# One fused transformer kernel: a filled row table and resident weights in one feed-forward stage, and a new order in two attentions

## The chip, the cores and the metric

One core of a Trainium2 chip runs the whole program. The metric is the device time of one execution in microseconds. Below, TensorE, VectorE, ScalarE, GpSimd and SyncE are the five engines; the profile calls them PE, DVE, ACT, POOL and SP. SP does no arithmetic here: it issues DMAs.

## The reference

Four layers, each an attention and a feed-forward with residual sums, over 32 sequences of 128 tokens of width 128. The three sub-layers that the change touches:

```python
# layer 1 feed-forward (the second layer): 8 experts, one per token
xr = x @ wg_red.T                                   # 128 -> 16
wg_unit = wg / jnp.maximum(jnp.linalg.norm(wg, axis=1, keepdims=True), EPS)
gates = jax.nn.softmax(xr @ wg_unit.T, axis=1)
indices_s, scores = jnp.argmax(gates, axis=1), jnp.max(gates, axis=1)
for e in range(E):
    mask = (indices_s == e).astype(x.dtype)[:, None]
    h = jax.nn.gelu(x @ w1[e] + b1[e], approximate=False)   # 128 -> 512
    out = out + mask * (h @ w2[e] + b2[e])                  # 512 -> 128
return out * scores[:, None]
...
# layers 2 and 3 attention: 16 heads of 8, keys and values from ctx_1024
scores = jnp.einsum('bhxe,bhye->bhxy', Q, K) * scale
attn = jax.nn.softmax(scores, axis=-1)
return jnp.einsum('bhxy,bhye->bhxe', attn, V)...reshape(B, Lx, H * hs) @ Wo + bo
```

Layer 3's attention also normalises queries and keys. Every sub-layer is `x = x + f(layernorm(x), ...)`.

## The kernel before

The program is nine stages, one function each, and each is a block in which all engines start together and at whose end they meet: the input (`phase_input`), then attention and feed-forward of layers 0 to 3. `X` (the residual stream) and `XNT` (its normalised transpose, the input of the next sub-layer) stay in on-chip memory from stage to stage. Each engine has its own instruction queue, written out in program order; engines hand over by semaphores.

**`phase_l1_xattn`** (317 to 773 us) is layer 1's attention. In it SP has no instruction.

**`phase_l1_ffn`** (773 to 1010 us) is layer 1's feed-forward. It sorts the tokens by expert, in two groups of 16 sequences, and works on tiles of 128 rows that each belong to one expert: 23 tiles a group (`TILES`), 46 in all (`ALL`). Its parts in time:

- *Prologue.* GpSimd makes tables of constants (`const_i`, by iota) and fills `pad`, the block of empty rows. VectorE casts the constants, scales the gate's rows (`wg`), and TensorE folds the two gate matrices into one, `router`, and forms the logits of 32 sequences. Then TensorE turns the 32 normalised sequences back to rows (ScalarE stores them in `xn`, each row of 129 words: 128 values and its number), while VectorE finds each token's best expert (`mask`). A matmul with a triangular matrix (`upto`) counts ranks (L1477), and from them VectorE works out the `place` of each row.
- *Row sends.* GpSimd sends each sequence's 128 rows to `expert_rows`, a table in DRAM, by an indirect DMA (`send`, L1417). Where an expert's rows don't fill the last tile, empty rows from `pad` are sent behind them (`send_pad`, L1422, 8 for a group); tiles without an expert are filled by one plain DMA of SP.
- *Tile loop.* For each tile n SP loads the expert's first weight into `w_slot` (4 of them, 258 KB; the expert's number is read into a register) and the tile's rows into `x_slot` (6 of them, 64.5 KB; issued once tile n - 6 has been scattered). TensorE turns the rows (L1483), multiplies up (L1490) and, two tiles later, down (L1499); ScalarE copies the turned rows (L1541) and takes the gelu (L1547); VectorE adds the bias into `y_slot` (`out`, L1663; it reads the expert's number as well); GpSimd scatters `y_slot` to `expert_out` in token order by the numbers in the rows (`send_out`, L1428). In the same queue of GpSimd stand the 8 pads and 16 row sends of the second group, six pads before the first output, then two of these sends a tile.
- *Tail of a group.* SP brings 4 sequences at a time back (`y_back`); VectorE multiplies by the gate's score, adds to `X` (L1673) and takes mean and variance (`sums`); GpSimd takes the root (L1435); VectorE normalises four at once (L1691); TensorE and ScalarE turn the result into `XNT`. The first group's tail runs in the tile loop, a quarter every third tile; the second's stands behind it.

**`phase_narrow`** is the attention of layers 2 (`kind == 2`, 1010 to 1284 us) and 3 (`kind == 3`, 1510 to 1804 us). A unit is one sequence. Its 16 heads are worked in four quads. `run_ticks` writes each engine's instructions from a list of stages, each with a lag: in each tick the engine runs its list from front to back for units that far behind. So the position in a list is the order in an engine's queue. For a quad: TensorE forms `scores` into a bank; VectorE's `row_max` takes the negative maximum of each head's row; ScalarE's `exp` writes `prob`, four instructions of one head each; TensorE's `turn_prob` transposes them into a bank, `copy_prob` copies that to `probT` (quads 0 and 2 on ScalarE, 1 and 3 on VectorE); TensorE's `values` multiplies with the values and with ones, for the sums. The lag of the transposes is one unit, that of the values two. Then the heads are normalised on VectorE, projected (`project_out`) and added to `X` (`residual`), and the sequence's layer norm follows (`normalise`, with GpSimd's root). GpSimd adds the output bias to `X` ahead of the residual (`add_bias`), and in `kind == 3` also prepares masked keys and the queries' root. TensorE's list before, for instance:

```python
(scores, S), (values(0), S + 2), (turn_prob(1), S + 1),
(turn_norm, NT), (values(1), S + 2), (turn_prob(2), S + 1)] +
front + [(values(2), S + 2), (turn_prob(3), S + 1), (values(3), S + 2), (project_out, S + 3),
         (project_v, S), (turn_prob(0), S)]
```

`front` is the projection of queries and keys (`kind == 2`) or their transposes and the projection (`kind == 3`).

## Time and profile before

| | us |
|---|---|
| runs, median of 3 (lowest, highest) | 2019.71 (2017.9, 2023.91) |
| the profiled execution, its own time | 2020.09 |
| its span, first to last instruction | 2018.3 |
| `phase_l1_xattn` | 317 to 773 |
| `phase_l1_ffn` | 773 to 1010 |
| `phase_narrow`, `kind == 2` | 1010 to 1284 |
| `phase_narrow`, `kind == 3` | 1510 to 1804 |
| busy: PE, DVE, ACT, POOL | 1670.0, 1276.7, 1074.2, 977.1 |

Times of the trace count from the span's first instruction. A busy share over the whole span mixes nine stages, each with a limit of its own; the stretches have to be read one by one. The mean granted clock of TensorE in this execution is 0.941 of its full 2.4 GHz.

### The profile page before, as it was taken

How to read it: one execution, taken by the hardware profiler on the slowest of the kernel's cores; microseconds unless marked ns; L12 is line 12 of the kernel's file. 1: busy time of each engine (PE TensorE's matmuls, PEld its weight loads, DVE VectorE, ACT ScalarE, POOL GpSimd, SP SyncE). 2: the span in 40 equal slices, each digit the busy share in tenths (PEclk: the TensorE clock that was granted, in tenths of full speed). 3: DMA queues.
4: the chain of work that ended last, by engine and by line, in shares of the span. 5: the costliest groups of instructions: out<-in, count | busy, mean ns of one | idle time of the engine just before them, and what ended most of it. 6: DMA issues, size and time to landing. Idle time of an engine off the chain costs nothing. (4 is left out here: it accounts for less than half of the span.)

```text
span 2018.3 us, 48726 instructions
## 1 busy us (share of the span) xinstructions
PE 1670.0 (83%) x14781; PEld 1328.9 (66%) x14781; DVE 1276.7 (63%) x3732; ACT 1074.2 (53%) x3606; POOL 977.1 (48%) x1165
## 2 busy tenths in 40 slices
PE   5688467999999996278378888899976888878999
PEld 4455346888888885267355665678864555547888
DVE  3488786666666662102448888576655889976555
ACT  1466114666676672145267777334436777753443
POOL 5488543333333331664266666233349999912220
PEclk9999999999999996599679999799987999998999
DMA  6233110000000000356200000000000000000000
GB/s 257 64 90 90 30 51 12 2 0 0 0 0 0 0 0 19 82 151 178 58 11 10 8 9 8 1 1 1 1 9 16 18 16 14 11 6 1 13 13 19
DMA packets 66472, 64.11 MB, mean 32 GB/s; under 512 B 9920, under 2 KB 51792, under 8 KB 65968
## 3 DMA queue, kind: packets, MB, share of 16 engines
q1 hardware_dynamic: 63344, 56.40, 9.7%
q0 software_dynamic: 3008, 6.19, 0.9%
q8 instruction: 66, 1.08, 0.2%
q14 instruction: 54, 0.44, 0.1%
HBM read 53.28 MB, written 9.27 MB: 31 GB/s over the span
## 5 line engine op out<-in xcount | busy, mean ns | idle before, releaser
L1256 ACT ACTIVATE a_prob<-bank,a_neg_max 128x128 f32<-128x128 f32 x1024 | 292.6, 421 | 35.8 <-DVE a_neg_max L1035 35.5
L875 ACT ACTIVATE a_prob<-bank,a_neg_max 128x128 f32<-128x128 f32 x512 | 180.7, 379 | 125.9 <-DVE a_neg_max L799 125.9
L1171 PE MATMUL bank<-ident,a_prob 128*128 128x128 f32 x1024 | 167.9, 288 | 70.1 <-DVE a_probT L1042 60.9
L1035 DVE TENSOR_REDUCE a_neg_max<-bank 128x4 f32<-128x512 f32 x256 | 164.2, 684 | 69.9 <-PE bank L1161 69.9
L855 POOL TENSOR_TENSOR a_prob<-a_prob,a_rden 128x512 f32<-128x512 f32 x128 | 130.5, 1039 | 126.5 <-DVE a_rden L837 126.4
L1171 PEld LDWEIGHTS bank<-ident,a_prob 128*128 128x128 f32 x1024 | 112.5, 144 | 119.8 <-ACT a_prob L1256 73.9
L1004 POOL TENSOR_TENSOR a_qk_rstd<-a_qk_var,minus_half 128x32 f32<-128x32 f32 x32 | 174.0, 5438 | 18.4 <-DVE a_normed L1074 17.4
L172 POOL TENSOR_TENSOR a_ln_rstd<-a_ln_var,minus_half 128x1 f32<-128x1 f32 x96 | 53.2, 554 | 224.3 <-DVE a_ln_var L167 224.3
L1953 DVE TENSOR_TENSOR mlp_wact<-mlp_act,mlp_choice 128x512 f32<-128x512 f32 x128 | 88.6, 692 | 93.3 <-PE bank L1762 92.4
L799 DVE TENSOR_REDUCE a_neg_max<-bank 128x4 f32<-128x512 f32 x128 | 82.5, 687 | 102.4 <-PE bank L714 99.1
L1796 ACT ACTIVATE mlp_sil<-bank 128x512 f32<-128x512 f32 x128 | 76.5, 598 | 120.9 <-DVE mlp_act L1946 87.7
L1266 ACT ACTIVATE a_probT<-bank 128x512 f32<-128x512 f32 x128 | 82.3, 643 | 106.4 <-PE bank L1171 106.4
L1773 PE MATMUL bank<-g_down,mlp_wactT 128*128 128x128 f32 x1024 | 136.3, 276 | 0.9
L1773 PEld LDWEIGHTS bank<-g_down,mlp_wactT 128*128 128x128 f32 x1024 | 124.3, 192 | 4.7 <-issue 4.7
L1802 ACT ACTIVATE mlp_wactT<-bank 128x512 f32<-128x512 f32 x128 | 76.4, 597 | 72.6 <-PE bank L1762 72.6
L1946 DVE TENSOR_TENSOR mlp_act<-bank,mlp_sil 128x512 f32<-128x512 f32 x128 | 88.2, 690 | 41.5 <-PE bank L1744 28.3
L875 ACT ACTIVATION_READ_ACCUMULATOR a_prob<-bank,a_neg_max 128x1 f32 x512 | 112.1, 219 | 0.0
L1826 POOL TENSOR_SCALAR mlp_x_high<-XNT 128x128 fp32r<-128x128 f32 x64 | 38.4, 600 | 151.1 <-PE bank L1744 151.1
L1042 DVE COPY a_probT<-bank 128x512 f32<-128x512 f32 x128 | 87.7, 686 | 32.4 <-PE bank L1171 32.4
L1663 DVE TENSOR_TENSOR mlp_y_slot<-bank,f_b 128x128 f32<-128x128 f32 x46 | 13.4, 292 | 133.4 <-PE bank L1499 131.4
L181 DVE TENSOR_SCALAR a_ln_xn<-X,a_ln_mean_var,a_ln_rstd 128x128 f32 (+1 forms) x96 | 77.4, 806 | 20.0 <-POOL a_ln_rstd L172 18.4
L1189 PE MATMUL bank<-a_probT,a_vals 128*32 128x128 f32 x2048 | 82.9, 280 | 3.0 <-DVE a_headsT L1050 3.0
(380 smaller groups left out, 4640.2 us busy)
## 6 DMA issues: line engine op xcount, KB each, us to landing
mlp_w_slot<-in_f_w1b SPq DMA_DIRECT2D x46, 258.0 KB, 3.0
...
mlp_x_slot<-expert_rows SPq DMA_DIRECT2D x46, 64.5 KB, 2.4
...
```

The source lines that it names most:

```text
L799: V.tensor_reduce(neg_max[:, odd, :], sc, AX.X, ALU.max, negate=True).then_inc(s["maxed"], 1)
L855: nc.gpsimd.tensor_tensor(p3, p3, bcast_last(rden[:, odd, :], P), ALU.mult) \
L875: ins = nc.scalar.activation(prob[:, h, odd, i * P:(i + 1) * P], R.bank[2 + odd][:, i * P:(i + 1) * P], ACT.Exp, bias=neg_max[:, odd, i:i ...
L1004: T2(qk_rstd[:, d, :], qk_var[:, d, :], R.minus_half[:, 0:32], ALU.pow).then_inc(s["qk_rstd"], 1)
L1035: V.tensor_reduce(neg_max[:, q, :], sc, AX.X, ALU.max, negate=True).then_inc(s["maxed"], 1)
L1042: V.tensor_copy(probT[:, d, q, :], R.bank[TURN_BANK][:, :]).then_inc(s["ptc_dve"], 1)
L1171: mm = T.transpose(R.bank[TURN_BANK][:, i * P:(i + 1) * P], prob[:, d, q, i * P:(i + 1) * P], R.ident[:, :])
L1189: mm = T.matmul(R.bank[VALUE_BANK][32 * q:32 * q + 32, what * P:(what + 1) * P], stationary, probT[:, d, q, i * P:(i + 1) * P], start=i == ...
L1256: ins = nc.scalar.activation(prob[:, d, q, i * P:(i + 1) * P], R.bank[2 + q][:, i * P:(i + 1) * P], ACT.Exp, bias=neg_max[:, q, i:i + 1])
L1773: mm = T.matmul(R.bank[6][:, 0:D], wactT[:, g, i * P:(i + 1) * P], W["down"][:, c, :], start=c == 0, stop=c == 7)
L1946: V.tensor_tensor(act_t[:, k % AHEAD, :], R.bank[2 + g][:, :], sil[:, g, :], ALU.mult) \
L1953: V.tensor_tensor(wact[:, g, :].rearrange("p (e i) -> p e i", i=I), act_t[:, k % AHEAD, :].rearrange("p (e i) -> p e i", i=I), bcast_last( ...
```

## The change

*In `phase_l1_xattn`* SP gets a block that fills the whole of `expert_rows`, now made when the program is built: 286 x 128 rows with zeros, and each row with the number of a spare place in `expert_out`, which has grown by as many rows. GpSimd makes the zeros and numbers.

*In `phase_l1_ffn`* the pads, their places and their sends are gone; GpSimd's `pow` for the gate comes ahead of its iotas; VectorE's cast of the constants comes behind the logits' maximum; TensorE's transposes to rows are split, eight sequences each at two places ahead of the logits and the other 16 behind them, and ScalarE's stores go with them. All eight first weights are loaded once (`w1`), and VectorE copies the expert's into `w_slot`, four tiles ahead, where SP loaded it from DRAM. GpSimd sends one sequence of the second group ahead of each of the first 16 outputs. The first group's tail is worked one sequence at a time, from tile 29 on (`add_back`), and the statistics have two buffers, so that in the second group's tail the next sums come ahead of a normalisation.

*In `phase_narrow`* the bias is added on TensorE, as a matmul of one row of ones with the bias ahead of the output projection into the same bank; and the lists of VectorE, ScalarE and TensorE have a new order.

```diff
@@ phase_l1_xattn
+            @block.sync
+            def _(sp):
+                n = Sorted.PER
+                sp.wait_ge(s["blank"], 2)
+                tiles = [(t, min(t + n, Sorted.ALL_ROWS)) for t in range(0, Sorted.ALL_ROWS, n)]
+                for t0, t1 in tiles:
+                    sp.dma_start(R.expert_rows[t0:t1, :, 0:P].rearrange("t p d -> p t d"), bcast_mid(zeros[:, :], t1 - t0)) \
+                        .then_inc(s["blanked"], 16)
+                    sp.dma_start(R.expert_rows[t0:t1, :, P:P + 1].rearrange("t p d -> p t d"),
+                                 spare_no[:, t0:t1].bitcast(F32).unsqueeze(2), allow_slow_non_contiguous=True) \
+                        .then_inc(s["blanked"], 16)
+                sp.wait_ge(s["blanked"], 32 * len(tiles))
...
@@ phase_narrow
-                    run_ticks(pool, B, 1, [(add_bias, 0), root, (split_qk, 0)])
+                    run_ticks(pool, B, 1, [root, (split_qk, 0)])
...
-                        (row_max(0, 1, 2), S), (copy_prob(1), S + 1), (row_max(3), S), (evac_v, S + 1),
+                        (row_max(0, 1), S), (copy_prob(1), S + 1), (row_max(2, 3), S), (evac_v, S + 1),
                         (residual, S + 4), (normalise, NT - 1), (copy_prob(3), S + 1), (normalise_heads, S + 2)])
...
-                    T.matmul(y_out, headsT[:, d, :], W["o"][:, :], start=True, stop=True).then_inc(s["y"], 1)
+                    T.matmul(y_out, R.ones[0:1, :], W["bo"][0:1, :], start=True, stop=False)
+                    T.matmul(y_out, headsT[:, d, :], W["o"][:, :], start=False, stop=True).then_inc(s["y"], 1)
...
-                    (turn_norm, NT), (values(1), S + 2), (turn_prob(2), S + 1)] +
-                    front + [(values(2), S + 2), (turn_prob(3), S + 1), (values(3), S + 2), (project_out, S + 3),
-                             (project_v, S), (turn_prob(0), S)])
+                    (turn_norm, NT), (values(1), S + 2), (turn_prob(2), S + 1), (values(2), S + 2)] +
+                    front + [(turn_prob(3), S + 1), (values(3), S + 2), (project_out, S + 3), (project_v, S),
+                             (turn_prob(0), S)])
...
-                        (exp(0, 1), S), (store, NT), (exp(2), S), (copy_prob(2), S + 1), (exp(3), S),
+                        (exp(0, 1), S), (store, NT), (copy_prob(2), S + 1), (exp(2, 3), S),
                         (copy_prob(0), S), (evac_q_k, Q)])
...
@@ phase_l1_ffn, SP
+                for e in range(E):
+                    sp.dma_start(w1[:, e, :], A["f1_w1b"][e, :, :]).then_inc(s_w1, 16)
                 sp.wait_ge(s_tables, 1)
                 for n in range(ALL):
                     g, t = n // TILES, n % TILES
-                    if n >= W_SLOTS:
-                        sp.wait_ge(s_gelu, n - W_SLOTS + 1)
-                    e = sp.value_load(expert_i[0:1, n:n + 1], min_val=0, max_val=E - 1)
-                    sp.dma_start(w_slot[:, n % W_SLOTS, :], A["f1_w1b"][bass.ds(e, 1), :, :]
-                                 .rearrange("a p n -> p (a n)")).then_inc(s_w[n % W_SLOTS], 16)
-                    if n == 0:
-                        sp.wait_ge(s_dummy, 16)
                     if t == 0:
-                        sp.wait_ge(s_rows[g], 16 * (N + E))
+                        sp.wait_ge(s_rows[g], 16 * N)
...
@@ phase_l1_ffn, GpSimd
-                later = [(send_pad, E + k) for k in range(E)] + [(send, N + b) for b in range(N)]
                 for n in range(ALL):
-                    for fn, at in later[(0 if n == 0 else 6 + 2 * (n - 1)):6 + 2 * n]:
-                        fn(at)
-                    if n in tail_norm:
-                        root(tail_norm[n])
+
+                    if n < N:
+                        send(N + n)
+                    if n in tail_root:
+                        root(tail_root[n])
                     send_out(n)
...
@@ phase_l1_ffn, VectorE
-                dve.wait_ge(s_pool, 7)
-                link(V.tensor_copy(const[:, :], const_i[:, :]))
...
                 link(V.tensor_tensor(lg[:, :, :], logits, bcast_last(best[:, :], E), ALU.subtract))
+                dve.wait_ge(s_pool, 7)
+                link(V.tensor_copy(const[:, :], const_i[:, :]))
...
+                def weights_of(n):
+                    e = expert_of[n] = dve.value_load(expert_i[0:1, n:n + 1], min_val=0, max_val=E - 1)
+                    if n == 0:
+                        dve.wait_ge(s_w1, 16 * E)
+                    wait(dve, s_gelu, n - W_SLOTS + 1)
+                    V.tensor_copy(w_slot[:, n % W_SLOTS, :], w1[:, bass.ds(e, 1), :].rearrange("p a n -> p (a n)")) \
+                        .then_inc(s_w, 1)
...
                 for n in range(ALL):
                     out(n)
-                    if n in tail_sums:
-                        sums(tail_sums[n])
+                    if n + W_SLOTS < ALL:
+                        weights_of(n + W_SLOTS)
                     if n in tail_norm:
                         normalise(tail_norm[n])
+                    if 0 <= n - TAIL < N:
+                        add_back((n - TAIL) // PB, (n - TAIL) % PB)
...
                 for q in range(PARTS):
                     sums(PARTS + q)
-                    normalise(PARTS + q)
+                    if q:
+                        normalise(PARTS + q - 1)
+                normalise(2 * PARTS - 1)
```

`add_back` does for one sequence what `sums` does for four: the multiply and add into `X`, the two statistics instructions, and behind the fourth sequence the variance.

GpSimd's queue in `phase_l1_ffn`, from the first row send on, before (`place_i` and `pad_i` hold the row numbers):

```order
L1417 DMA expert_rows<-mlp_xn,mlp_place_i 36608x129 x16
L1422 DMA expert_rows<-mlp_pad,mlp_pad_i 36608x129 x14
L1428 DMA expert_out<-mlp_y_slot,mlp_x_slot 7936x128
L1422 DMA expert_rows<-mlp_pad,mlp_pad_i 36608x129 x2
L1428 DMA expert_out<-mlp_y_slot,mlp_x_slot 7936x128
L1417 DMA expert_rows<-mlp_xn,mlp_place_i 36608x129 x2
```

The same place after:

```order
L1424 DMA expert_rows<-mlp_xn,mlp_place_i 36608x129 x17
L1430 DMA expert_out<-mlp_y_slot,mlp_x_slot 40704x128
L1424 DMA expert_rows<-mlp_xn,mlp_place_i 36608x129
L1430 DMA expert_out<-mlp_y_slot,mlp_x_slot 40704x128
L1424 DMA expert_rows<-mlp_xn,mlp_place_i 36608x129
```

The 14 pads between the 16 row sends and the first output are gone, and one row send stands before each output instead of two.

ScalarE's queue in `phase_narrow`, `kind == 2`, one unit (the exponentials are a quad's four heads each; L197 stores the turned layer norm, L1266 is `copy_prob`), before:

```order
L1256 ACTIVATE a_prob<-bank,a_neg_max 128x128 x8
L197 ACTIVATE XNT<-bank 128x128
L1256 ACTIVATE a_prob<-bank,a_neg_max 128x128 x4
L1266 ACTIVATE a_probT<-bank 128x512
L1256 ACTIVATE a_prob<-bank,a_neg_max 128x128 x4
L1266 ACTIVATE a_probT<-bank 128x512
L1228 ACTIVATE a_q_k<-bank,a_scaled_q 128x128
L1230 ACTIVATE a_q_k<-bank,l_bqk 128x128
```

and after:

```order
L1284 ACTIVATE a_prob<-bank,a_neg_max 128x128 x8
L197 ACTIVATE XNT<-bank 128x128
L1294 ACTIVATE a_probT<-bank 128x512
L1284 ACTIVATE a_prob<-bank,a_neg_max 128x128 x8
L1294 ACTIVATE a_probT<-bank 128x512
L1256 ACTIVATE a_q_k<-bank,a_scaled_q 128x128
L1258 ACTIVATE a_q_k<-bank,l_bqk 128x128
```

The first copy has moved ahead of quad 2's four exponentials.

VectorE's queue in the same unit, before:

```order
L1035 TENSOR_REDUCE a_neg_max<-bank 128x4 x3
L1042 COPY a_probT<-bank 128x512
L1035 TENSOR_REDUCE a_neg_max<-bank 128x4
L1026 TENSOR_TENSOR a_vals<-bank,l_bv 128x16x8
L1059 TENSOR_TENSOR X<-bank,X 128x128
```

and after:

```order
L1063 TENSOR_REDUCE a_neg_max<-bank 128x4 x2
L1070 COPY a_probT<-bank 128x512
L1063 TENSOR_REDUCE a_neg_max<-bank 128x4 x2
L1054 TENSOR_TENSOR a_vals<-bank,l_bv 128x16x8
L1086 TENSOR_TENSOR X<-bank,X 128x128
```

The copy of quad 1 has moved ahead of quad 2's maximum; the rest of the unit stands as it was.

## Rows read from the trace of the kernel before

**Rows 1.** Table of stretches: us; PE, PEld, DVE, ACT, POOL busy; PEclk, DMA share, GB/s

```profile
317.00:773.00 456.00, 444.03 (x4322) 389.67 (x4322) 284.40 (x782) 306.33 (x1284) 147.72 (x161) 0.99 0.00 0
844.00:978.00 134.00, 108.96 (x798) 98.86 (x798) 27.92 (x114) 62.67 (x234) 68.56 (x72) 0.93 0.58 153
```

**Rows 2.** Timeline, prologue of `phase_l1_ffn`: start, us busy, instruction [idle before <-releaser]

```profile
774.66 3.29 POOL L1409 MEMSET mlp_pad<- 128x3840 f32 x1
...
774.71 3.35 DVE L1573 CAST mlp_const<-mlp_const_i 128x179 f32<-128x179 int32 x1 [2.50 <-POOL mlp_const_i L1405]
...
781.04 13.82 PE L1468 MATMUL bank<-mlp_router,XNT 128*128 128x8 f32 x64 [0.33 <-DVE mlp_router L1582]
...
798.50 0.60 DVE L1596 TENSOR_TENSOR mlp_mask<-mlp_gate,mlp_best 128x256 f32<-128x256 f32 x1
...
803.19 0.60 PE L1477 MATMUL bank<-mlp_mask,upto 128*128 128x256 f32 x2
```

**Rows 3.** Timeline, the end of the row sends and the first tile

```profile
809.97 1.23 POOL L1417 DMA_INDIRECT expert_rows<-mlp_xn,mlp_place_i  x1 [30.72 <-DVE mlp_pad_i L1626]
...
839.28 0.96 POOL L1422 DMA_INDIRECT expert_rows<-mlp_pad,mlp_pad_i  x1 [0.30 <-issue]
...
842.36 0.33 SPq L1390 DMA_DIRECT2D mlp_x_slot<-expert_rows  x1
...
844.38 0.45 PE L1483 MATMUL bank<-ident,mlp_x_slot 128*128 128x128 f32 x1 [40.16 <-DMA mlp_x_slot<-expert_rows]
...
853.21 0.29 DVE L1663 TENSOR_TENSOR mlp_y_slot<-bank,f_b 128x128 f32<-128x128 f32 x1 [38.24 <-PE bank L1499]
```

**Rows 4.** Line 1483: what TensorE waits for, us and times

```profile
  DMA mlp_x_slot<-expert_rows: 66.7, 21
```

**Rows 5.** Timeline, one unit of `phase_narrow`, `kind == 2`

```profile
1129.45 0.51 PE L1161 MATMUL bank<-a_k_masked_high,a_q_high 32*128 32x512 f32 x4
...
1131.26 2.17 ACT L1256 ACTIVATE a_prob<-bank,a_neg_max 128x128 f32<-128x128 f32 x8 [0.58 <-DVE a_neg_max L1035]
...
1134.42 0.69 ACT L1266 ACTIVATE a_probT<-bank 128x512 f32<-128x512 f32 x1
...
1135.17 0.66 PE L1171 MATMUL bank<-ident,a_prob 128*128 128x128 f32 x4
...
1135.86 0.69 DVE L1042 COPY a_probT<-bank 128x512 f32<-128x512 f32 x1 [0.54 <-PE bank L1171]
...
1137.41 0.50 PE L1161 MATMUL bank<-a_k_masked_high,a_q_high 32*128 32x512 f32 x4
```

**Rows 6.** Timeline, `phase_narrow`, `kind == 3`

```profile
1649.76 1.27 POOL L1009 TENSOR_TENSOR a_k_masked<-a_kT,head_of_quad 128x512 f32<-128x512 f32 x1
...
1649.88 1.24 DVE L181 TENSOR_SCALAR a_ln_xn<-X,a_ln_mean_var,a_ln_rstd 128x128 f32 x1
```

**Rows 7.** DMA issues: count, KB each, median us from issue to landing

```profile
expert_rows<-mlp_pad SPq DMA_DIRECT2D x1, 903.0 KB, 6.9
expert_out<-mlp_y_slot,mlp_x_slot POOLq DMA_INDIRECT x46, 2.8
```

**Rows 8.** Timeline, last output and tail of `phase_l1_ffn`

```profile
977.25 0.29 DVE L1663 TENSOR_TENSOR mlp_y_slot<-bank,f_b 128x128 f32<-128x128 f32 x1 [1.00 <-PE bank L1499]
...
983.23 1.14 DVE L1673 SCALAR_TENSOR_TENSOR X<-mlp_y_back,mlp_score,X 128x128 f32<-128x128 f32 x4 [5.68 <-DMA mlp_y_back<-expert_out]
...
988.09 1.13 DVE L1673 SCALAR_TENSOR_TENSOR X<-mlp_y_back,mlp_score,X 128x128 f32<-128x128 f32 x4
```

**Rows 9.** Timeline, group-zero tail work inside the tile loop

```profile
945.01 1.28 DVE L1691 TENSOR_SCALAR mlp_normed<-X,mlp_mean_var,mlp_rstd 128x128 f32<-128x128 f32 x4 [0.22 <-POOL mlp_rstd L1435]
...
945.17 1.09 POOL L1428 DMA_INDIRECT expert_out<-mlp_y_slot,mlp_x_slot  x1 [0.20 <-issue]
...
952.18 0.29 DVE L1663 TENSOR_TENSOR mlp_y_slot<-bank,f_b 128x128 f32<-128x128 f32 x1 [0.65 <-issue]
```

**Rows 10.** Line view, VectorE: busy us, mean ns | idle us before

```profile
L1592 DVE TENSOR_SCALAR mlp_gate<-mlp_gate 128x256 f32<-128x256 f32 x1 | 0.3, 295 | 0.0
```

193 lines of the change are left out of this document (105 added, 88 removed).

## The prediction

> **What bounds the kernel now.** I read the table of stretches first, since a share of the whole span says little about nine stages with different limits. Two of its rows matter [rows 1]. In the third attention stage (`phase_l1_xattn`, 317 to 773 us) the DMA share is 0.00: the queues have nothing to do for 456 us. In the tile loop of `phase_l1_ffn` (844 to 978 us) TensorE is busy 109 of 134 us and the DMA engines 0.58 of the time, so no engine is full there, and something waits.
>
> Then the timeline, stretch by stretch.
>
> Prologue of `phase_l1_ffn` [rows 2]: VectorE's first instruction is the cast of the constants; it starts with GpSimd's memset of `pad` (3.29 us) and ends with it, 3.35 us for 179 columns, so the logits start only at 781.04. They take 13.8 us; behind them stand 32 transposes, and the matmul that counts ranks starts at 803.19 although its mask was complete at 799.1 (798.50 plus 0.60).
>
> Rows sent out [rows 3]: GpSimd issues 16 row scatters and 8 pad scatters, the first at 809.97, the 24th at 839.28, one each (839.28 - 809.97) / 23 = 1.27 us. SP then issues the first `x_slot` at 842.36 and TensorE's first turn follows at 844.38. Nothing else ends this wait.
>
> Tile loop [rows 4]: before 21 of the 46 turns TensorE waits for `x_slot`, 66.7 us in all: a slot, not an engine, is late.
>
> Narrow attention, `kind == 2` [rows 5]: scores at 1129.45 and again at 1137.41, a period of 7.96 us. The path through it: scores to the first exponential 1.81; exponentials 0 and 1 2.17; exponential 2, then `copy_prob(2)` from 1134.42; `turn_prob(3)` at 1135.17; `values(3)`, both projections and `turn_prob(0)` 2.24 until the next scores. VectorE stands idle 0.54 before its `copy_prob(3)`, so it isn't the bound.
>
> Narrow attention, `kind == 3` [rows 6]: VectorE waits for nothing ahead of the normalisation, and one of 128 columns takes 1.24 us beside GpSimd's `k_masked`.
>
> **The change, part by part.**
>
> *Fill: 0 us.* 34 DMAs from SP write 286 x 128 = 36,608 rows of 512 B and as many row numbers of 4 B. It is hidden by the 456 us without DMA [rows 1], and SP has nothing else in that stage; uncovered it would cost its whole length. The nearest row: 14 x 128 = 1,792 pad rows of 516 B landed in 6.9 us [rows 7], 3.85 ns each, so the 512-byte part is 141 us at most. No row shows a scattered 4-byte write. Bounds: nothing below, since the other write of the same row goes out anyway; above, the price of a 516-byte row, another 141 us. I take the upper one, 282 us, which fits. GpSimd's memset and iota come before its first need. What would make it late is rival one.
>
> *Prologue: -6.3 us.* Memset and cast leave the head of the chain: VectorE starts near 773.9 instead of 778.1 (774.71 plus 3.35, and issue). Eight transposes now stand ahead of the chain and eight within it, at about 0.22 us each (13.82 us for 64 passes of the logits is 0.216): 0.4 us of the first eight are exposed, 1.4 of the second. The logits then start near 778.6, 2.4 earlier, and so does the mask, at 796.7. The 16 transposes left behind the logits (3.5 us at 0.216, 4 with the waits for ScalarE's copies) end by 796.4, so the ranks start at 796.8: 803.2 - 796.8 = 6.4, of which I take 6.3. The cast moves under the wait for ScalarE's exponential; nothing waits for it.
>
> *Eight pad scatters less ahead of group zero: 8 x 1.27 = -10.1 us.* The first turn comes at 844.4 - 6.3 - 10.1 = 828.0.
>
> *Tile loop: -18.4 us.* Before: from the first turn to the last output 977.25 - 844.38 = 132.9 [rows 3, 8]. After, in three parts. (a) GpSimd has one row scatter and one output scatter for each of tiles 0 to 15: 2.54 us a tile instead of 3.8 with two row or pad scatters. First output and its scatter 9.1 after the first turn (853.21 + 0.29 - 844.38 [rows 3]), 15 x 2.54 = 38.1 more, and turn 21, which needs the slot of tile 15, about 5.6 later (landing 2.8 [rows 7], SP's issue 0.8, an estimate, load 2.0 from SP's issue to the first turn [rows 3]): 53 us. (b) Tiles 22 to 28 and 42 to 45: the ring of six `x_slot`s. A slot is held for its load (2.0), two periods T plus 2.1 on the engines, 0.6 to the scatter, landing 2.8 and SP's 0.8 (the middle ones estimated from the timeline): 6 T = 2 T + 8.3, T = 2.07. Without the weight DMA in SP's queue and on the DMA engines, the rest of the wait goes. 11 x 2.07 = 22.8. (c) Tiles 29 to 41 carry on VectorE an output of 0.29, a register load that shows as 0.65 of idle time [rows 9] of which 0.5 stays exposed, a weight copy, one `add_back` (three small instructions, the first 0.29 a piece in a run of four [rows 8]; 0.8 with links) and a quarter of a normalisation (1.28 for four [rows 9]) with its variance, 0.4. The weight copy is unknown: no 128x516 copy within SBUF is in the trace. The nearest row, 256 columns from SBUF to SBUF, took 0.295 [rows 10]. Bounds: 0.295, if it were all start, and 2 x 0.295 = 0.59, if it were all columns. I take 0.45, between the two. Sum 2.46 a tile, 13 x 2.46 = 32.0. Last output 5.2 after the last turn. 53 + 22.8 + 31.9 + 5.2 (an estimate from the last tiles before) = 113.0, plus 1.5 of the 2.1 that copies and scatters do to each other (next paragraph): 114.5, against 132.9.
>
> The port: a scatter beside VectorE's normalisation took 1.09 us instead of 0.96, and that normalisation 1.28 for four [rows 9]; 0.13 x 16 scatters on GpSimd's path is 2.1 us. The cast of [rows 2] shows the lock at full price, 3.35 us behind a memset. The Trainium skill, SBUF — State Buffer, section "SBUF: two separate sides", says the pair of ports that VectorE and GpSimd share is held for a whole instruction, and that descriptors of GpSimd's DMAs are blocked while an fp32 copy within SBUF runs. By that rule each of 16 copies would hold a scatter for its full 0.45 us, 7.2 us in place of 2.1. The cast agrees with the lock, the scatter of 1.09 us only in part.
>
> *Tail: -3.0 us.* After the last output, four rounds of sums, root, normalisation take 988.09 - 983.23 = 4.86 us each [rows 8]; with two buffers the root and its hand-overs, of which I estimate 1.27 us a round from the timeline, hide behind the next sums in three rounds: -3.8. One root and one `add_back` now stand before the last scatter: +0.8.
>
> *Narrow attention, `kind == 2`: -16.8 us.* `copy_prob(2)` moves ahead of exponential 2 and starts 1.0 us earlier, if `turn_prob(2)` is done: its `copy_prob(1)` now follows two reductions, not three. `values(2)` moves ahead of the projection, which waits for ScalarE's store, so `turn_prob(3)` comes 0.82 earlier (4.9 instead of 5.72 after the scores: 1.81, 2.17, a copy of 0.69 and hand-overs of 0.2). The bias is now a one-row matmul ahead of the output projection; no such matmul is in the trace. Bounds: nothing, if it hides in a wait, and 0.30, half of the two 256-column matmuls in [rows 2]; in between, one of 128 columns takes 0.17 in a run of four transposes [rows 5] and 0.216 in the 64 passes of the logits [rows 2]. I take 0.22, as it is on the chain. Gain 0.6 a period: 7.36. VectorE's own loop is 7.96 - 0.54 = 7.42 at most, and some of that is its copy waiting to be used by TensorE; so the two are close, and I take TensorE's. 28 periods (of the 31, those at full pace) x 0.6 = 16.8; bounds 28 x 0.2 and 28 x 0.73.
>
> *Narrow attention, `kind == 3`: 0 us.* The same reordering, but VectorE's sum doesn't change: it has the same four reductions, copies and normalisation, only in another order, and no wait that the order could shorten stands ahead of its long normalisation [rows 6]. GpSimd loses the bias addition and waits that much longer.
>
> **Sum.** This execution took 2020.1 us (span 2018.3, 1.8 around it), the median of the runs is 2019.7. 6.3 + 10.1 + 18.4 + 3.0 + 16.8 = 54.6. 2020.1 - 54.6 = 1965.5, and less the 0.4 by which the median lies below this execution about 1965 us.
>
> **Rivals.** *One, slower: the fill does not fit.* If a scattered 4-byte write costs more than (456 - 141) / 36,608 = 8.6 ns, 2.2 times a 516-byte row, the stage waits at its end; beyond 10.1 ns all gains are gone. At 20 ns: 141 + 732 - 456 = 417 us more, 2382 us. Against it: 2.2 times as long for a 128th of the bytes. For it: no row. The Trainium skill, DMA: Bandwidth & Descriptors, section "Specifications", says that writes under 512 B become read-modify-writes; no run here shows it. Chance 0.06.
>
> *Two: VectorE or the port takes the loop's gain.* With copies that the port stretches to 0.88, as it stretches a normalisation from 0.32 [rows 9] to 1.24 [rows 6], and that also hold each scatter back by half their time, tiles 0 to 15 take 2.54 + 0.44 = 2.98, and tiles 29 to 41 2.46 + 0.43 = 2.9: as before (132.9 / 46 = 2.9), so the loop gives nothing, 1984 us. For it: the cast of 3.35 us. Against: no copy stands on TensorE's path before tile 29. Chance 0.18.
>
> *Three: the 8-head attention of `kind == 2` keeps its period,* because `turn_prob(0)` still waits for VectorE's last copy with its normalisation held by GpSimd: 1982 us. Chance 0.2; with two together, 2000 us, 0.04.
>
> *Four: `kind == 3` gains too.* The normalisation of 1.24 us [rows 6] runs beside GpSimd's `k_masked`; shifted off it, it takes 0.32 [rows 9], 28 x 0.9 = 25 us, 1940 us. The order gives no reason for the shift. Chance 0.08.
>
> **How the numbers follow.** Forecast 0.44, rivals as above. The likeliest case alone has 1950 to 1980, by the bounds of copy, lock and bias matmul. The range takes in two and three and reaches towards four: 1943 to 1996, without rival one, most of four and some of two and three together. A measurement of this kernel can tell 0.3%, 6 us: faster 0.92, same 0.02, slower 0.06.
>
> **What would show it.** Right: the third attention stage as long as before with its DMAs done well ahead of its end; the first turn some 16 us earlier after the stage's start; outputs of tiles 0 to 15 at 2.5 us and later 2.0 to 2.5; scores of `kind == 2` every 7.4 us and of `kind == 3` at the pace they have now. Wrong: SP waiting at the end of the third attention stage, GpSimd scatters of 1.3 us and more, VectorE without idle time before tile 29, or an unchanged period of 7.95.

## The result, and the profile after

The changed kernel took 1961.28 us (median of 4 runs, 1960.33 to 1962.77) against 2019.1 us for the kernel before in the same comparison: a ratio of 0.971, with a 95% interval from 0.9696 to 0.9724. Forecast were 1965 us, in a range from 1943 to 1996. The profiled execution took 1960.35 us, its span 1958.6.

Where the 59.7 us between the two spans (2018.3 and 1958.6) lie, by stages as the first instruction of one follows the first of another:

| place | forecast | measured |
|---|---|---|
| fill, in layer 1's attention | 0 | 0 (453.0 us instead of 453.2; the feed-forward begins 0.7 us later, which the earlier stages lost) |
| until the first turn: prologue and pads | -16.4 | -14.6, and -15.3 from the stage's own start |
| tile loop, first turn to last output | -18.4 | -19.2 |
| tail, until the next stage | -3.0 | -4.0 |
| layer 2's attention | -16.8 | -17.0 |
| layer 2's feed-forward | 0 | -0.9 |
| layer 3's attention | 0 | -6.4 |
| layer 3's feed-forward | 0 | +2.3 |

Layer 3's feed-forward is no part of the change: in the executions told below it takes between 201.7 and 204.6 us, whatever the kernel, and 202.0 in the kernel before.

First the table of stretches (columns as in [rows 1]), for the attention in which the fill runs, and with ten-microsecond pieces around the fill's end:

```profile
317.00:773.00 456.00, 443.73 (x4322) 389.54 (x4322) 284.96 (x783) 306.55 (x1284) 148.46 (x164) 1.00 0.38 42
```

```profile
460.00:470.00 10.00, 10.00 (x97) 8.78 (x97) 8.66 (x24) 7.60 (x36) 2.55 (x3) 1.00 1.24 110
470.00:480.00 10.00, 10.00 (x106) 8.71 (x102) 5.57 (x17) 6.83 (x26) 4.07 (x5) 1.00 0.04 0
```

The DMA engines, idle there before, are busy from 322 us, when SP issues the first fill, to 470 us: 148 us, and then nothing (0.04 in the ten us behind) until the end of the stage, 300 us later. All four engines are as busy as in [rows 1].

The timeline from the logits to the last output (start, busy us, instruction, idle before and its releaser):

```profile
779.15 13.66 PE L1479 MATMUL bank<-mlp_router,XNT 128*128 128x8 f32 x64
...
793.84 0.25 DVE L1599 CAST mlp_const<-mlp_const_i 128x178 f32<-128x178 int32 x1
...
796.44 0.59 DVE L1609 TENSOR_TENSOR mlp_mask<-mlp_gate,mlp_best 128x256 f32<-128x256 f32 x1
797.09 1.22 PE L1484 MATMUL bank<-mlp_mask,upto 128*128 128x256 f32 x2 [0.32 <-DVE mlp_mask L1609]
...
804.91 1.23 POOL L1424 DMA_INDIRECT expert_rows<-mlp_xn,mlp_place_i  x1 [28.45 <-DVE mlp_place_i L1634]
...
825.98 0.96 POOL L1424 DMA_INDIRECT expert_rows<-mlp_xn,mlp_place_i  x1 [0.30 <-issue]
...
829.75 0.45 PE L1490 MATMUL bank<-ident,mlp_x_slot 128*128 128x128 f32 x1 [30.59 <-DMA mlp_x_slot<-expert_rows]
...
844.40 0.96 POOL L1430 DMA_INDIRECT expert_out<-mlp_y_slot,mlp_x_slot  x1 [0.31 <-DVE mlp_y_slot L1681]
...
846.92 0.96 POOL L1430 DMA_INDIRECT expert_out<-mlp_y_slot,mlp_x_slot  x1 [0.30 <-issue]
...
943.46 0.29 DVE L1681 TENSOR_TENSOR mlp_y_slot<-bank,f_b 128x128 f32<-128x128 f32 x1
```

The ranks' matmul stands right behind the mask, with nothing between, and starts 6.1 us earlier than in [rows 2]. But it takes 1.22 us where it took 0.60: TensorE's granted clock is 0.50 of full speed, the lower of its two levels, from 797 to 800 us, while before it was 1.00 around this matmul (803 to 804.5 us). So the first row send comes only 5.1 us earlier, and from there to the first turn it is 24.8 us instead of 34.4 [rows 3]: 9.6 us for the eight pads. Two scatters of the first 16 tiles stand 2.52 us apart, with one row send between them: GpSimd's pace, as forecast. What TensorE waits for ahead of the turns (the columns of [rows 4]):

```profile
  DMA mlp_x_slot<-expert_rows: 39.6, 12
```

Of this, 30.59 us stand ahead of the first turn, so 9.0 are left in the loop. Of the 66.7 us of [rows 4], 40.16 stand ahead of the first turn [rows 3], so it was 26.5 before, the weight loads' waits counted in both.

The tail (same columns): of the four sums of four sequences, the second follows after 2.57 us and the others at 3.80, where [rows 8] has 4.86. The first starts 7.6 us after the last output, where it was 6.0 before.

```profile
951.02 1.14 DVE L1707 SCALAR_TENSOR_TENSOR X<-mlp_y_back,mlp_score,X 128x128 f32<-128x128 f32 x4 [4.91 <-DMA mlp_y_back<-expert_out]
...
953.59 1.14 DVE L1707 SCALAR_TENSOR_TENSOR X<-mlp_y_back,mlp_score,X 128x128 f32<-128x128 f32 x4
...
957.39 1.14 DVE L1707 SCALAR_TENSOR_TENSOR X<-mlp_y_back,mlp_score,X 128x128 f32<-128x128 f32 x4
...
961.19 1.14 DVE L1707 SCALAR_TENSOR_TENSOR X<-mlp_y_back,mlp_score,X 128x128 f32<-128x128 f32 x4
```

One unit of layer 2's attention, to be held against [rows 5]:

```profile
1099.14 0.51 PE L1188 MATMUL bank<-a_k_masked_high,a_q_high 32*128 32x512 f32 x4
...
1100.95 2.17 ACT L1284 ACTIVATE a_prob<-bank,a_neg_max 128x128 f32<-128x128 f32 x8 [0.59 <-DVE a_neg_max L1063]
...
1103.12 0.66 ACT L1294 ACTIVATE a_probT<-bank 128x512 f32<-128x512 f32 x1
...
1104.09 0.60 PE L1198 MATMUL bank<-ident,a_prob 128*128 128x128 f32 x4
...
1104.62 0.64 PE L1216 MATMUL bank<-a_probT,a_ones_at 128*32 128x128 f32 x16
1104.89 0.56 POOL L172 TENSOR_TENSOR a_ln_rstd<-a_ln_var,minus_half 128x1 f32<-128x1 f32 x1
...
1105.19 0.48 PE L1227 MATMUL bank<-l_bo,ones 1*128 1x128 f32 x2
...
1105.60 0.49 PE L1228 MATMUL bank<-l_o,a_headsT 128*128 128x128 f32 x2
...
1106.15 0.60 PE L1198 MATMUL bank<-ident,a_prob 128*128 128x128 f32 x4
...
1106.68 0.50 PE L1188 MATMUL bank<-a_k_masked_high,a_q_high 32*128 32x512 f32 x4
```

The period is 7.54 us, not 7.36. The copy now follows the first eight exponentials at once (1103.12), `turn_prob(3)` (1104.09) comes 4.95 us behind the scores instead of 5.72. But from there to the next scores it is 2.59 us instead of 2.24, since the bias matmul holds the projection up by 0.41 (1105.19 to 1105.60), not by 0.22.

### The profile page after: what moved, and what is told of

It is laid out like the page before. It is cut to its first block and busy times, and to the rows that moved or that the text cites. A ratio compares the mean times of both kernels' runs of the same rounds, so it can differ in the third digit from the quotient of the medians.

```text
span 1958.6 us, 48656 instructions
## 1 busy us (share of the span) xinstructions
PE 1682.2 (86%) x14909; PEld 1344.1 (69%) x14909; DVE 1291.2 (66%) x3775; ACT 1074.4 (55%) x3606; POOL 932.7 (48%) x1084
## 3 DMA queue, kind: packets, MB, share of 16 engines
q1 hardware_dynamic: 129824, 64.32, 16.4%
## 5 line engine op out<-in xcount | busy, mean ns | idle before, releaser
L1284 ACT ACTIVATE a_prob<-bank,a_neg_max 128x128 f32<-128x128 f32 x1024 | 281.9, 423 | 35.6 <-DVE a_neg_max L1063 35.1
L908 ACT ACTIVATE a_prob<-bank,a_neg_max 128x128 f32<-128x128 f32 x512 | 180.7, 379 | 126.3 <-DVE a_neg_max L829 126.3
L181 DVE TENSOR_SCALAR a_ln_xn<-X,a_ln_mean_var,a_ln_rstd 128x128 f32 (+1 forms) x96 | 76.1, 793 | 20.0 <-POOL a_ln_rstd L172 18.4
L528 PE MATMUL bank<-m_qm,m_ct 128*128 128x512 f32 x64 | 66.1, 1137 | 22.7 <-ACT m_qm L558 13.7
L536 PEld LDWEIGHTS bank<-m_vaug,m_cT 128*128 128x128 f32 x256 | 62.3, 334 | 32.9 <-issue 26.3
## 6 DMA issues: line engine op xcount, KB each, us to landing
ctxT<-in_ctxT SPq DMA_DIRECT2D x1, 2048.0 KB, 10.5
```

The lines of the kernel that those rows point to most:

```text
L908: ins = nc.scalar.activation(prob[:, h, odd, i * P:(i + 1) * P], R.bank[2 + odd][:, i * P:(i + 1) * P], ACT.Exp, bias=neg_max[:, odd, i:i ...
L1284: ins = nc.scalar.activation(prob[:, d, q, i * P:(i + 1) * P], R.bank[2 + q][:, i * P:(i + 1) * P], ACT.Exp, bias=neg_max[:, q, i:i + 1])
```

## The experiments

Each run changes one thing, in the changed kernel unless it says otherwise. All times stand against 1961.28 us. They come from other sessions, in which the kernel before took 2020.7 to 2023.7 us (medians) and the changed kernel was not run again; so a few us between two times decide nothing; the ratios to the kernel before and the stages in the traces say more.

**Each half alone.** `ffn_alone` is the changed kernel with `phase_narrow` of before; `narrow_alone` the kernel before with the changed `phase_narrow`.

```diff
 # ffn_alone: phase_narrow of before
-                    run_ticks(pool, B, 1, [root, (split_qk, 0)])
+                    run_ticks(pool, B, 1, [(add_bias, 0), root, (split_qk, 0)])
...
 # narrow_alone: phase_l1_xattn, phase_l1_ffn and build of before
```

> The changed kernel with both 8-head attentions as they were before. Theory A, the parts add up: the feed-forward gives its 37.8 us (14.6 until the first turn, 19.2 in the tile loop, 4.0 behind it) and nothing else moves, so 1981 us, within 2. Rival: the attentions gain part of what they show only because they begin elsewhere against the clock; then this run is below 1978 and the periods of the attentions are shorter than 7.95 and 8.7 us.

> The kernel before with both attentions as changed. Theory A: layer 2's attention 17 us shorter, with scores every 7.54 us in the middle, layer 3's 6 us shorter at its head and end and not in the middle (8.7 us a unit): 1996 us, within 2. Rival (layer 3's gain belongs to other places of the clock): layer 3's attention as long as before, 2002 us.

Measured: 1979.97 us (ratio 0.9792, 0.9772 to 0.9813) and 2000.04 us (0.9889, 0.9866 to 0.9912). The first is within 2 us of the sum; layer 2's and 3's scores come every 7.96 and 8.7 us there and their attentions take 279.5 and 320.3 us (before: 279.6 and 319.1), so they gain nothing from where they begin. The second is 4 us above what theory A expects and 2 below its rival's, with runs from 1995 to 2002 us, but the kernel before took 2022.29 us beside it: by the ratio it stands at 1996.7 of 2019.1 us. Its stages say the same: layer 2's attention takes 262.2 us instead of 279.6, layer 3's 313.4 instead of 319.1. In layer 3 the middle of the stage has the old pace (8.7 us); the gain is at the start (units 5 to 7: 7.64 instead of 7.93) and at the end (the last three 7.48 instead of 8.10). So it belongs to the changed `phase_narrow` and not to where the stage begins.

**The price of the bias.** `bias_on_gpsimd` puts the addition back on GpSimd, in layers 2 and 3, and keeps the order; `bias_behind` puts the bias matmul behind the projection.

```diff
 # bias_on_gpsimd
+                def add_bias(u, d, g):
+                    T2(row(R.X, u), row(R.X, u), W["bo"][:, :], ALU.add).then_inc(s["biased"], 1)
...
-                    T.matmul(y_out, R.ones[0:1, :], W["bo"][0:1, :], start=True, stop=False)
-                    T.matmul(y_out, headsT[:, d, :], W["o"][:, :], start=False, stop=True).then_inc(s["y"], 1)
+                    T.matmul(y_out, headsT[:, d, :], W["o"][:, :], start=True, stop=True).then_inc(s["y"], 1)
...
 # bias_behind
+                    T.matmul(y_out, headsT[:, d, :], W["o"][:, :], start=True, stop=False)
+                    T.matmul(y_out, R.ones[0:1, :], W["bo"][0:1, :], start=False, stop=True).then_inc(s["y"], 1)
```

> The changed kernel with the output bias added on GpSimd again, the new order kept. Theory A: the bias matmul stands on TensorE's chain with the 0.41 us by which it delays the projection; without it layer 2's scores come every 7.13 us, 31 x 0.41 = 12.7 us less in that stage, 1949 us; layer 3 keeps 8.7 us a unit. Rival B: VectorE's queue or GpSimd's addition beside it takes the bound: a period of 7.4 us or more, 1957 to 1962 us. Rival C: in layer 3 the addition lengthens GpSimd's queue and the gain at its end is lost, 2 us on top of either.

> The changed kernel with the bias matmul behind the output projection and not ahead of it. Theory A: a one-row matmul costs its 0.41 us of TensorE's chain wherever it stands, so layer 2's scores still come every 7.54 us and the time is 1960 to 1963 us. Rival: 0.41 us is what it costs only behind the value matmuls, and behind another 128-column matmul it takes 0.22 as predicted: a period of 7.35 us, 1955 us.

Measured: 1946.63 us (0.9633, 0.9614 to 0.9652) and 1966.13 us (0.9735, 0.9711 to 0.9761 of before). In the timeline of the first, TensorE's scores:

```profile
1102.45 0.50 PE L1194 MATMUL bank<-a_k_masked_high,a_q_high 32*128 32x512 f32 x4
...
1109.58 0.50 PE L1194 MATMUL bank<-a_k_masked_high,a_q_high 32*128 32x512 f32 x4
```

7.13 us, as theory A has it: the order alone gives 7.95 - 7.13 = 0.82 us a unit, and the matmul takes half of that back. The time is not the bias's alone, though. Layer 2's attention takes 253.6 us, 9.0 less and not 12.7 (two early units run partly at the lower clock here, as told in the section on the prediction), layer 3's 312.0 instead of 312.7, and the rest of the 14.7 us lies in other stages, 2.4 in layer 1's feed-forward and 1.7 in layer 3's. In the second run, the end of a unit:

```profile
1109.64 0.49 PE L1227 MATMUL bank<-l_o,a_headsT 128*128 128x128 f32 x2
1110.06 0.48 PE L1228 MATMUL bank<-l_bo,ones 1*128 1x128 f32 x2
1110.47 0.49 PE L1173 MATMUL bank<-l_kv,a_cv 128*128 128x128 f32 x2
1110.80 0.60 PE L1198 MATMUL bank<-ident,a_prob 128*128 128x128 f32 x4
```

and the same place in `bias_on_gpsimd`, which has no bias matmul:

```profile
1108.50 0.49 PE L1233 MATMUL bank<-l_o,a_headsT 128*128 128x128 f32 x2
1108.83 0.39 PE L1179 MATMUL bank<-l_kv,a_cv 128*128 128x128 f32 x2
1109.05 0.60 PE L1204 MATMUL bank<-ident,a_prob 128*128 128x128 f32 x4
```

From the projection to the transposes it is 1.16 us with the bias in between and 0.55 without: the one-row matmul costs 0.61 there, and 0.41 in the changed kernel ahead of the projection (1105.19 to 1106.15 is 0.96, less 0.55). The periods agree: 7.13 + 0.61 = 7.74, measured 7.73, and 7.13 + 0.41 = 7.54. So both theories miss: the price depends on the place, and at neither is it as low as 0.22. Why it differs, no run shows.

**Resident weights.** `weights_by_dma` lets SP load the first weights tile by tile again, without VectorE's copies.

```diff
-                for e in range(E):
-                    sp.dma_start(w1[:, e, :], A["f1_w1b"][e, :, :]).then_inc(s_w1, 16)
...
+                    if n >= W_SLOTS:
+                        sp.wait_ge(s_gelu, n - W_SLOTS + 1)
+                    e = sp.value_load(expert_i[0:1, n:n + 1], min_val=0, max_val=E - 1)
+                    sp.dma_start(w_slot[:, n % W_SLOTS, :], A["f1_w1b"][bass.ds(e, 1), :, :]
+                                 .rearrange("a p n -> p (a n)")).then_inc(s_w[n % W_SLOTS], 16)
```

> The changed kernel with the first weights loaded by SP into the four slots for each tile again, and no copy on VectorE; all else as changed. Theory A: what residency gives is a quicker turn of the six row slots from tile 16 on, since SP issues one DMA a tile and not two and the rows' load has the DMA engines to itself: without it some 0.2 to 0.3 us a tile more over 30 tiles, 1967 to 1970 us. Rival: residency gives nothing, since GpSimd's queue and VectorE set the pace and the copies cost what the DMAs did: 1959 to 1963 us.

Measured: 1969.01 us (0.9745, 0.9727 to 0.9763), 7.7 us more, as theory A has it; the loop takes 122.5 us, where the changed loop takes 111.2 to 115.9 in the runs told here (113.7 in the changed kernel's own). SP's queue in its timeline:

```profile
842.38 0.33 SPq L1406 DMA_DIRECT2D mlp_x_slot<-expert_rows  x1
843.48 0.33 SPq L1399 DMA_DIRECT2D mlp_w_slot<-in_f_w1b  x1
845.09 0.33 SPq L1406 DMA_DIRECT2D mlp_x_slot<-expert_rows  x1
```

Two issues in a row stand 1.1 us apart when SP waits for nothing between them (the 1.6 behind holds a wait for a scatter), so two DMAs cost SP at least 2.2 us a tile, more than the 1.90 at which turns follow each other when nothing is late. The rows also land later, 2.4 us after their issue instead of 2.1 in the changed kernel (medians), with the DMA engines busy for 0.61 of the loop instead of 0.25; which of the two costs the time was not separated. Of the 19.2 us of the loop 7 to 11 are thus the weights'. The rest is left to the pads, the sends and the first group's tail, which no run takes apart. The first 16 turns take 43.3 us there (37.8 to 40.4 in the other runs with six slots and the changed loop), although the theory put the cost behind tile 16.

**The copies and the port.** `copy_more` adds a copy of 258 columns ahead of each weight copy.

```diff
+                    wait(dve, s_spare, n - 1)
+                    V.tensor_copy(w_spare[:, n % 2, :], w1[:, 0, 0:2 * P + 2]).then_inc(s_spare, 1)
                     V.tensor_copy(w_slot[:, n % W_SLOTS, :], w1[:, bass.ds(e, 1), :].rearrange("p a n -> p (a n)")) \
```

> The changed kernel with one more copy of half the length (128x258, to a spare place) ahead of each weight copy on VectorE, about 0.3 us a tile more. Theory A: the copies hold neither GpSimd's scatters (0.96 us beside a copy of 0.43) nor TensorE before tile 29: scatters stay at 0.96 us, the first 16 turns stay at 38 us, and at most 13 x 0.3 = 4 us come on top where VectorE also carries the first group's tail; 1961 to 1966 us. Rival (the shared port): scatters of 1.2 us or more, the first 16 turns 4 us longer or more, 1968 us or more.

Measured: 1964.66 us (2 runs). The view of lines by form (busy us, mean ns of one | idle before, releasers), scatters and copies of the changed kernel, and then of this one:

```profile
L1430 POOL DMA_INDIRECT expert_out<-mlp_y_slot,mlp_x_slot x46 | 44.5, 967 | 48.7 <-DVE mlp_y_slot L1681 45.3 <-issue 3.3
...
L1673 DVE COPY mlp_w_slot<-mlp_w 128x516 f32 x46 | 20.3, 442 | 23.0 <-issue 14.8 <-ACT mlp_h L1560 8.3
```

```profile
L1431 POOL DMA_INDIRECT expert_out<-mlp_y_slot,mlp_x_slot x46 | 45.1, 980 | 51.5 <-DVE mlp_y_slot L1684 47.7 <-issue 3.9
...
L1676 DVE COPY mlp_w_slot<-mlp_w 128x516 f32 x46 | 20.0, 435 | 0.0
L1675 DVE COPY mlp_w_spare<-mlp_w 128x258 f32<-128x258 f32 x46 | 14.5, 316 | 20.7 <-issue 10.9 <-ACT mlp_h L1561 8.6 <-DVE mlp_row_i L1661 1.0
```

A scatter takes 0.967 us on the mean, and 0.980 with 1.7 times the copy time beside it. Copies and scatters do lie beside each other: 37 of the changed kernel's 78 scatters and sends share 0.3 us or more with a copy, and they take 0.969 us, the 33 that share nothing 0.980. So the copies don't hold the scatters. The first 16 turns take 40.4 us, where kernels with the same queues take 37.8 to 40.3. From turn 28 to 41 it is 33.1 us against 30.4, but that stretch takes 27.6 to 33.7 in the kernels of this section that share its instructions, so whether VectorE bounds it stays open.

**Sends, bring-back and slots.** `early_sends` puts 7 of the second group's sends ahead of the first output, `spread_back` issues the four bring-back DMAs three tiles apart.

```diff
 # early_sends
-                    if n < N:
-                        send(N + n)
+                    for b in range(0 if n == 0 else 7 + n - 1, min(7 + n, N)):
+                        send(N + b)
...
 # spread_back
-                    if g == 1 and t == X_SLOTS:
-                        bring_back(0)
+                    if g == 1 and t in range(X_SLOTS, X_SLOTS + 3 * PARTS, 3):
+                        bring_back(0, ((t - X_SLOTS) // 3,))
```

> The changed kernel with 7 of the second group's 16 row sends ahead of the first output, in the 10 us in which GpSimd waits for it, and one ahead of each output after that. Theory A: GpSimd's queue sets the pace of the first 16 tiles (2.53 us a tile for two DMAs), so tiles 10 to 16 go at 1.9 to 2.1 us and the loop is 3 us shorter; about 1958 us. Rival: those tiles wait for their slots anyway and nothing changes.

> The changed kernel with the four DMAs that bring the first group's outputs back (256 KB each) issued three tiles apart and not at once behind tile 29's rows. Theory A: at once they hold up the rows of tiles 27 and 28 (turns 3.7 and 4.1 us apart where 1.9 is usual, and the clock at half speed behind the gap), so spread out they give back 3 to 4 us of the loop; 1957 to 1959 us. Rival: the gap is due to the outputs that the DMAs wait for, and it stays: 1961 us.

Measured: 1960.74 and 1957.34 us (2 runs each; ratios to before 0.9697, 0.9651 to 0.9742, and 0.968, 0.9634 to 0.9726). The sends quicken their own tiles, turns 16 to 21 taking 9.6 us instead of 12.8, but turns 28 to 41 take 33.5 instead of 30.4, within the range told above for that stretch. So the 3 us of theory A don't show in the time, and two runs can't rule them out. The spread's time is where theory A has it, though two runs leave its interval overlapping that of the changed kernel. Its turns say more: 22 to 34 take 25.3 us, and 24.8 in `three_together` below, where the six kernels whose loop has the changed kernel's instructions take 27.2 to 29.2. So spreading gives 2 to 4 us there. The table of stretches around tile 28, of the changed kernel and then of this one:

```profile
892.00:896.00 4.00, 1.87 (x15) 1.50 (x15) 0.72 (x2) 1.59 (x7) 1.04 (x2) 1.00 0.27 70
896.00:900.00 4.00, 4.00 (x24) 4.00 (x23) 0.72 (x2) 1.17 (x6) 0.96 (x1) 0.57 0.73 198
```

```profile
892.00:896.00 4.00, 2.79 (x23) 2.41 (x23) 0.72 (x2) 2.20 (x9) 1.17 (x2) 1.00 0.24 65
896.00:900.00 4.00, 4.00 (x39) 4.00 (x38) 1.44 (x4) 2.25 (x10) 1.92 (x2) 1.00 0.41 112
```

In the changed kernel TensorE is idle for half of a stretch, and behind the gap its granted clock is 0.57, 24 matmuls in 4 us; in this run the clock stays at 1.00 and it does 39. But this gap begins with a late row slot, ahead of the DMAs (issued at 896.23), and turns 26 to 28 take 7.7 us there and 4.0 to 8.0 in the other kernels that issue all four at once. So the DMAs don't make the gap by themselves; which part of the 2 to 4 us is theirs and which the clock's was not separated.

**The fill.** `numbers_twice` writes the row numbers a second time, into a table of its own.

```diff
+                    sp.dma_start(R.more_rows[t0:t1, :, P:P + 1].rearrange("t p d -> p t d"),
+                                 spare_no[:, t0:t1].bitcast(F32).unsqueeze(2), allow_slow_non_contiguous=True) \
+                        .then_inc(s["blanked"], 16)
```

> The changed kernel with the 36,608 spare row numbers (4 bytes each) written a second time, into a table of their own that nothing reads. The fill took 148 us. Theory A: a row of 512 bytes takes 3.9 ns and a lone word next to nothing, since both together took 148 us: the fill ends after 160 to 175 us and nothing else moves, 1961 us. Rival: a lone word costs about half of the pair, so the fill takes 220 us; the time still doesn't move, since 300 us of cover are left.

Measured: 1963.72 us (2 runs, 1960.17 and 1967.27). The table of stretches:

```profile
500.00:520.00 20.00, 20.00 (x201) 17.81 (x196) 11.70 (x31) 12.97 (x56) 6.58 (x7) 1.00 1.11 91
518.00:520.00 2.00, 2.00 (x19) 1.85 (x18) 1.98 (x5) 1.77 (x11) 0.00 (x0) 1.00 0.41 1
520.00:522.00 2.00, 2.00 (x21) 1.67 (x21) 1.32 (x9) 2.00 (x11) 0.53 (x2) 1.00 0.00 0
```

The fill starts at 324 us, 2 later than in the changed kernel, and ends at 519 and not at 470: 195 us instead of 148, so 47 us for 36,608 words, 1.3 ns each, between the two theories. What is left for the 512-byte rows, if the two simply add, is 101 us, 2.8 ns each. The attention takes 453.6 us, as in all kernels here (452.9 to 453.8; 453.2 before).

**Layer 3's bound, and the moves together.** `late_mask` moves one step in GpSimd's queue; `three_together` is this, layer 2's bias on GpSimd and the spread; `eight_slots` adds two row slots to it.

```diff
-                    run_ticks(pool, B, 1, [(qk_root, 3), (mask_k, TQ + 1), (copy_x, 0), root])
+                    run_ticks(pool, B, 1, [(qk_root, 3), (copy_x, 0), root, (mask_k, TQ + 1)])
...
-    W_SLOTS, X_SLOTS, Y_SLOTS = 4, 6, 4
+    W_SLOTS, X_SLOTS, Y_SLOTS = 4, 8, 4
```

> The changed kernel with one step moved in GpSimd's queue in layer 3's attention: the masked keys come behind the copy and the root and not ahead of them. Theory A: layer 3 keeps 8.7 us a unit because the masked keys (1.27 us) run beside VectorE's normalisation and stretch it from 0.34 to 1.23 us, and VectorE is the bound; moved away, the normalisation takes 0.34 to 0.5 us and a unit 7.8 to 8.0 us over some 23 units, so 16 to 20 us less, 1942 to 1945 us. Rival: the masked keys then stretch another instruction of VectorE (the queries' normalisation, 0.42 us) or come late for the scores, and the unit stays at 8.6 us or more, 1959 us or more.

> The changed kernel with three moves together: layer 2's bias on GpSimd again, layer 3's masked keys behind copy and root, and the outputs of the first group brought back three tiles apart. If the parts add up: 12 us from layer 2's attention, 16 to 20 us from layer 3's if the step there holds, 4 us from the tile loop, 1926 to 1930 us; without the step in layer 3, 1945 us.

> The three moves together and eight row slots in the tile loop in place of six. Theory A, the prediction's ring: from tile 21 on six slots hold a turn at 2.1 us or more (6 T = 2 T + 8.3), eight would allow 1.4, so TensorE's own 1.9 us sets the pace and the 11 tiles without the first group's tail give back 3 to 5 us: 1928 to 1930 us. Rival: what holds these tiles is the clock and VectorE, not the slots, and the time stays within 1931 to 1935 us.

Measured: 1950.3 us (0.9649, 0.963 to 0.9667), 1932.65 us (0.9562, 0.9547 to 0.9577) and 1924.96 us (0.9529, 0.9513 to 0.9545). In the timeline, masked keys on GpSimd and the normalisation on VectorE, of the changed kernel and then of `late_mask`:

```profile
1590.68 1.27 POOL L1037 TENSOR_TENSOR a_k_masked<-a_kT,head_of_quad 128x512 f32<-128x512 f32 x1
1590.81 1.23 DVE L181 TENSOR_SCALAR a_ln_xn<-X,a_ln_mean_var,a_ln_rstd 128x128 f32 x1
```

```profile
1582.98 0.34 DVE L181 TENSOR_SCALAR a_ln_xn<-X,a_ln_mean_var,a_ln_rstd 128x128 f32 x1
...
1583.71 1.27 POOL L1037 TENSOR_TENSOR a_k_masked<-a_kT,head_of_quad 128x512 f32<-128x512 f32 x1
...
1585.42 5.43 POOL L1032 TENSOR_TENSOR a_qk_rstd<-a_qk_var,minus_half 128x32 f32<-128x32 f32 x1 [0.45 <-DVE a_normed L1101]
```

Out of each other's way the normalisation takes 0.34 us and a unit 8.05, a little above what was expected: 299.2 us for the stage instead of 312.7, 13.5 less where 16 to 20 were expected, and the time lies 5 us above theory A's. The move also lets GpSimd's copy and root run 1.3 us earlier. But from 1540 to 1680 us of the changed kernel VectorE waits for nothing but the scores (10.5 us), never for GpSimd, so the shorter normalisation is the likely cause; no run parts the two. What bounds the unit now is open: GpSimd has 5.43 + 0.46 + 0.56 + 1.27 = 7.7 us of work and 0.45 of waiting a unit, and TensorE is busy for 136.8 of the same 140 us (127.0 in the changed kernel). The three moves together give 28.6 us, 3 less than the least that was expected. The eight slots give 7.7 us more. Of this the loop has 5.1 (106.7 instead of 111.8), and layer 2's attention, which this run doesn't touch, 2.0 (two early units without the lower clock). The loop's gain is not where the ring of the forecast puts it: turns 0 to 16 take 35.8 instead of 40.3 us, turns 21 to 28 even 17.9 instead of 15.9. `eight_slots` is the fastest version here, 36.3 us below the changed kernel.

## Why the prediction was right, and where it wasn't

*Fill: 0 us.* Right; the upper bound of 282 us was twice what it took (148), as the lone words cost 1.3 ns and not the price of a row, and the rows 2.8 and not 3.85. Rival one is out: it needed 8.6. The Trainium skill, DMA: Bandwidth & Descriptors, section "Specifications", calls writes under 512 B read-modify-writes; whatever happens to a lone word, 1.3 ns of the fill is all that it costs here.

*Prologue -6.3 and pads -10.1.* The stage's own start is 0.7 us late; from there the first send is 5.7 earlier, the pads gave 9.6. The step that failed is the price of the ranks' matmuls, taken from [rows 2]: at half clock, 2.2 us pass from the start of the first to the copy of their result (797.09 to 799.26), where it was 1.1 (803.19 to 804.33). The ranks themselves started 0.4 earlier than forecast, counted from the stage's start, which leaves 0.6 short.

*Tile loop -18.4.* The sum (114.5) held within 1 us (113.7), its parts less so, and they cancel. Part (a), GpSimd's pace, gave 53 us up to turn 21 and took 50.6: the pace of 2.54 was right, but the first output's scatter came 7.1 us after the first turn and not 9.1, a time taken from the loop with two DMAs a tile in SP's queue (with them again, in `weights_by_dma`, it is 8.9). Part (b), the ring, gave 22.8 us and took 27.0 (18.5 from turn 21 to 28 and 8.5 from 41 to 45): the gap and the clock behind it, which the rows around tile 28 show, were not in it. In the five other kernels with this loop, turns 21 to 28 take 14.6 to 18.4 us, where the ring gives 14.5. Part (c) gave 32.0 (its own terms add up to 2.44 a tile, not 2.46) and took 30.4. The weight copy was forecast at 0.45 us and takes 0.442. The forecast's reason, a late slot, was right, though its 66.7 us were mostly the wait ahead of the first turn; within the loop the wait fell from 26.5 to 9.0 us.

*The port.* I added 1.5 us for copies and scatters; scatters stay at 0.967 us. By the Trainium skill, SBUF — State Buffer, section "SBUF: two separate sides", the copies should have held the scatters; `copy_more` disagrees for these copies. Where both engines work on data, the rule and this case agree: the cast that took 3.35 us beside GpSimd's memset takes 0.25 where GpSimd is idle (793.84), and `late_mask` frees 0.9 us of VectorE a unit by moving one GpSimd instruction. Rival two is out in the loop.

*Tail -3.0.* It was -4.0, and its terms were off. From the first sums to the end of the last normalisation it takes 15.1 us instead of 19.4, so 4.3 less where 3.8 were forecast; the first sums come 1.6 later behind the last output where 0.8 were; and 1.3 less pass from the last normalisation to the next stage, for which the traces give no cause.

*Layer 2's attention -16.8.* Rival three is out, and the sum is nearly exact, but by luck. The step that failed is the period: 0.6 a unit was forecast, 0.41 came (7.95 to 7.54). The order gave 0.82 alone (`bias_on_gpsimd`), as forecast for `turn_prob(3)`, but the bias matmul cost 0.41, above its upper bound of 0.30: no row of before had a matmul of one row, and I took the price of matmuls of full height that follow each other. The path to `turn_prob(3)` is another, too: the copy that it was to wait for ends at 1103.78, and what stands ahead of it, without idle time, are the two matmuls of the queries' and keys' projection, from 1103.54 on. The stage's first and last units, which the forecast left out, gave most of the rest: 9.19 + 8.31 us there were before and 8.18 + 6.75 after, and the last unit 9.49 and 7.31, together 4.75 us. Not even these are the order's alone. In `copy_more` and three more executions with the same instructions in this stage the two early units take 8.5 + 8.3 and the stage 264.5 to 264.8 us, 15 less than before and not 17: TensorE's clock rises later there. The table of stretches, of the changed kernel and then of `copy_more`:

```profile
995.00:1000.00 5.00, 4.67 (x75) 3.13 (x75) 3.28 (x6) 3.90 (x14) 3.06 (x6) 0.99 0.05 13
```

```profile
995.00:1000.00 5.00, 4.00 (x17) 3.58 (x18) 2.49 (x5) 4.09 (x15) 2.20 (x2) 0.50 0.00 0
```

And the last unit takes 7.94 us in `ffn_alone`, which has the instructions of before.

*Layer 3's attention 0.* The step that failed is that VectorE's sum bounds the whole stage. It does in the middle, where the unit stays at 8.7 us; at the start and the end, where fewer steps run, the changed `phase_narrow` shortens it as in layer 2, 6.4 us in all (5.7 in `narrow_alone`). Rival four was the right mechanism at the wrong place: the normalisation was not shifted off GpSimd's instruction by this change, but where it is, the stage gains 13.5 us.

So 1965 came out 4 us above the median, and 5.1 above between the two profiled executions (59.7 instead of 54.6). Layer 3's attention gave 6.4 us, tail and loop 1.8 and layer 2's attention and feed-forward 1.1 that were not forecast, against 2.3 that layer 3's feed-forward took, 1.1 that prologue and pads lacked and 0.7 lost ahead of them. That the misses nearly cancel is luck.
